# Squared-relu experts: half of each down product in three rounded passes instead of one fp32 product

**Profiler page.** The page is one execution under the profiler, slowest core; times in us unless marked ns, Lnnn a source line. Parts: engine busy times, 40 slices in busy tenths (PEclk is TensorE's granted clock), DMA queues, the critical chain, the costliest instruction groups (busy, mean ns, idle before and its releaser), DMA issues. The chain is left out here.

```text
span 1132.0 us, 18077 instructions
## 1 busy us (share of the span) xinstructions
PE 1045.5 (92%) x6180; PEld 879.3 (78%) x6180; DVE 763.1 (67%) x1344; ACT 599.5 (53%) x1059; POOL 562.3 (50%) x408
## 2 busy tenths in 40 slices
PE   5899999999999999999998989998888887999992
PEld 4788888888887888888887676664666586999992
DVE  4777764777566776657774654466687855788887
ACT  3566653666545666446662433342533235888881
POOL 1574623656335564335650256773324676755553
PEclk9999999999999999999999899999998898999996
DMA  7400440001800672000000236651300266777766
GB/s 198 52 29 1 53 41 3 19 11 33 61 2 2 223 215 84 1 1 1 1 1 1 77 98 208 209 195 56 107 1 5 100 211 214 237 236 234 233 218 212
DMA packets 45641, 109.92 MB, mean 97 GB/s; under 512 B 8519, under 2 KB 26069, under 8 KB 43504
## 3 DMA queue, kind: packets, MB, share of 16 engines
q1 hardware_dynamic: 38640, 95.46, 30.4%
q0 software_dynamic: 6912, 13.30, 3.1%
HBM read 94.27 MB, written 41.29 MB: 120 GB/s over the span
## 5 line engine op out<-in xcount | busy, mean ns | idle before, releaser
L422 POOL TENSOR_TENSOR at_prob<-at_prob,at_inv_sum 128x1024 f32<-128x1024 f32 x128 | 243.8, 1907 | 287.4 <-DVE at_inv_sum L647 287.4
L612 ACT ACTIVATE at_pt_h<-ps 128x512 fp32r<-128x512 f32 x256 | 139.1, 596 | 147.8 <-PE ps L537 147.7
L697 DVE TENSOR_TENSOR at_pt_l<-ps,at_pt_h 128x512 fp32r<-128x512 f32 x256 | 164.5, 684 | 60.6 <-ACT at_pt_h L612 60.5
L686 DVE TENSOR_REDUCE at_neg_max<-ps 128x1 f32<-128x1024 f32 x128 | 156.1, 1219 | 40.4 <-PE ps L41 40.0
L579 ACT ACTIVATE at_prob<-ps,at_neg_max 128x1024 f32<-128x1024 f32 x128 | 143.8, 1123 | 18.4 <-DVE at_neg_max L686 18.4
L537 PE MATMUL ps<-ident,at_prob 128*128 128x128 f32 x1024 | 133.0, 273 | 3.8 <-POOL at_prob L422 3.8
L537 PEld LDWEIGHTS ps<-ident,at_prob 128*128 128x128 f32 x1024 | 119.2, 140 | 20.9 <-POOL at_prob L422 4.7
L2079 POOL DMA_INDIRECT lines<-f_y,f_x_raw x96 | 96.3, 1003 | 71.8 <-ACT f_y L1995 43.7
L39 PE MATMUL ps<-at_k_h,at_q_h 128*128 128x512 f32 x256 | 108.9, 425 | 0.0
L41 PE MATMUL ps<-at_k_h,at_q_l 128*128 128x512 f32 x256 | 100.7, 393 | 0.0
L39 PE MATMUL ps<-at_pt_h,at_v_h 128*128 128x512 f32 x256 | 100.5, 392 | 0.0
(11 more groups left out here) (314 smaller groups left out, 2509.0 us busy)
## 6 DMA issues: line engine op xcount, KB each, us to landing
e_raw<-in_we SPq DMA_DIRECT2D x32, 624.0 KB, 4.1
f_cw_row<-cw SPq DMA_DIRECT2D x32, 512.0 KB, 4.4
slots<-in_empty SPq DMA_DIRECT2D x4, 3456.0 KB, 43.7
f_x_raw<-slots SPq DMA_DIRECT2D x32, 432.0 KB, 4.7
lines<-in_empty SPq DMA_DIRECT2D x3, 2048.0 KB, 32.5
f_e_raw<-in_we SPq DMA_DIRECT2D x32, 128.0 KB, 2.7
at_wq_raw<-in_wq SPq DMA_DIRECT2D x4, 512.0 KB, 3.3
at_wo_raw<-in_wo SPq DMA_DIRECT2D x4, 512.0 KB, 3.3
```

Of the source, the lines that this page charges most:

```text
L422: nc.gpsimd.tensor_tensor(prob[:, t % RING, :], prob[:, t % RING, :], inv_sum[:, t:t + 1].broadcast_to([P, T]), ALU.mult).then_inc(normed, 1)
L612: nc.scalar.activation(pt_h[:, e[1] % PT, :], turned(e[1]), ACT.Copy).then_inc(pt_high, 1)
L686: nc.vector.tensor_reduce(neg_max[:, t:t + 1], slot(n, start), AX.XY, ALU.max, negate=True).then_inc(maxed, 1)
L697: nc.vector.tensor_tensor(pt_l[:, e[1] % PT, :], turned(e[1]), pt_h[:, e[1] % PT, :].bitcast(F32), ALU.subtract).then_inc(pt_split, 1)
```

**Timings so far.**

- time of the profiled execution: 1133.82 us
- its span on the core: 1132.0 us
- TensorE matmul busy: 1045.5 us (92%)
- VectorE busy: 763.1 us (67%)
- ScalarE busy: 599.5 us (53%)
- GpSimd busy: 562.3 us (50%)
- down products, line 926, first to last start: 676.9 to 770.7 us
- TensorE busy from 700 to 740 us: 20.00 of each 20.00 us, granted clock 1.00
- VectorE and ScalarE busy from 700 to 720 us: 9.87 and 7.53 of 20.00 us

**Computes.**

```python
x_lat = x @ fc1_w.T
h = relu2(jnp.einsum('tl,eil->eti', x_lat, w1))     # relu2(x) = square(relu(x))
h = h * cw.T[:, :, None]
y_lat = jnp.einsum('eti,eli->tl', h, w2)            # the down product, summed over the experts
routed = y_lat @ fc2_w.T
shared = relu2(x @ shared_up_w.T) @ shared_down_w.T
return (shared + routed).reshape(orig_shape)
```

**Change tried.** From the fourth expert on, the first 512 tokens of each down product are made in three passes of high and low parts; the other 512 tokens stay in plain fp32. For this, the down weights are rounded and split together with the up weights (128 x 256 in place of 128 x 128 elements). ScalarE rounds the weighed activations of expert n-2 twice, once into PSUM bank 6 or 7 and once into SBUF, and VectorE subtracts the copy in PSUM to get the low part. Both do this behind their other work of step n. TensorE uses the parts at step n+1. The buffer `cw_t` moves into a row of `cw_row`.

```diff
-    DOWN_LAG, AHEAD, REFILL = 3, 2, 4
+    DOWN_LAG, HIGH_LAG, AHEAD, REFILL = 3, 2, 2, 4
+    PLAIN = 3
...
-        e_h, e_l = sb("e_h", [P, BODY, P], F32R), sb("e_l", [P, BODY, P], F32R)
+        e_h, e_l = sb("e_h", [P, BODY, 2, P], F32R), sb("e_l", [P, BODY, 2, P], F32R)
+        d_h, d_l = sb("d_h", [P, 2, BANK], F32R), sb("d_l", [P, 2, BANK], F32R)
...
+        def rounded(m):
+            return ps[:, 6 + m % 2, :].bitcast(F32R)
...
 TensorE, step n, behind the up product of expert n
-                        for b in range(NB):
-                            cols = slice(b * BANK, (b + 1) * BANK)
-                            last = nc.tensor.matmul(ps[:, 4 + b, :], e_raw[:, m, 1, :], act_of(m)[:, cols], start=first, stop=final)
-                        last.then_inc(down_done, 1)
+                        if known(it, r, DOWN_LAG + PLAIN):
+                            pe.wait_ge(act_high, down_high(n - DOWN_LAG) + 1)
+                            pe.wait_ge(act_split, down_low(n - DOWN_LAG))
+                            product(nc, ps[:, 4, :], e_h[:, m, 1, :], e_l[:, m, 1, :], d_h[:, m % 2, :], d_l[:, m % 2, :], False, final)
+                        else:
+                            nc.tensor.matmul(ps[:, 4, :], e_raw[:, m, 1, :], act_of(m)[:, 0:BANK], start=first, stop=False)
+                        nc.tensor.matmul(ps[:, 5, :], e_raw[:, m, 1, :], act_of(m)[:, BANK:], start=first, stop=final)\
+                            .then_inc(down_done, 1)
...
 ScalarE, step n, behind the relu of expert n and the high weights of expert n+2
+                    if known(it, r, HIGH_LAG + PLAIN):
+                        m = (r - HIGH_LAG) % BODY
+                        act_e.wait_ge(weighed, n - HIGH_LAG + 1)
+                        if isinstance(it, int) and n == HIGH_LAG + PLAIN:
+                            act_e.wait_ge(shared_added, NB)
+                        if known(it, r, HIGH_LAG + PLAIN + 2):
+                            act_e.wait_ge(act_split, down_low(n - HIGH_LAG - 2))
+                        nc.scalar.activation(rounded(m), act_of(m)[:, 0:BANK], ACT.Copy).then_inc(act_high, 1)
+                        act_e.wait_ge(down_done, n - HIGH_LAG - 1)
+                        nc.scalar.activation(d_h[:, m % 2, :], act_of(m)[:, 0:BANK], ACT.Copy).then_inc(act_high, 1)
...
 VectorE, step n, behind the square of expert n and the low weights of expert n+2
+                    if known(it, r, HIGH_LAG + PLAIN):
+                        m = (r - HIGH_LAG) % BODY
+                        dve.wait_ge(act_high, down_high(n - HIGH_LAG))
+                        dve.wait_ge(down_done, n - HIGH_LAG - 1)
+                        nc.vector.tensor_tensor(d_l[:, m % 2, :], act_of(m)[:, 0:BANK], rounded(m).bitcast(F32),
+                                                ALU.subtract).then_inc(act_split, 1)
```

More of the change, by code:

```diff
@@ L776, in squared_relu_experts_phase @@
         cw, total = sb("cw", [P, TT, EXP0]), sb("total", [P, TT])
-        cw_t = sb("cw_t", [EXP0, T])
+        cw_t = cw_row[0:EXP0, ROWS - 1, :]
         cw_dram = net.cw_dram[0]
@@ L801, in act_of, with down_high, down_low @@
             return act[:, (r + SH0) % RING, :]
+        def down_high(n):
+            return 2 * n + (SH0 - 2 * PLAIN + 1)
+        def down_low(n):
+            return n + (SH0 - EARLY - PLAIN + 1)
+        def rounded(m):
+            return ps[:, 6 + m % 2, :].bitcast(F32R)
         def blocks(ap):
@@ L911, in step @@
                             cols = slice(b * BANK, (b + 1) * BANK)
-                            last = product(nc, slot(1 + SH0 + r)[:, b, :], e_h[:, r, :], e_l[:, r, :],
+                            last = product(nc, slot(1 + SH0 + r)[:, b, :], e_h[:, r, 0, :], e_l[:, r, 0, :],
                                            lat_h[:, cols], lat_l[:, cols], True, True)
@@ L951, in high_weights @@
                         act_e.wait_ge(down_done, it * BODY + (r - BODY + 1))
-                    nc.scalar.activation(e_h[:, r % BODY, :], e_raw[:, r % RAW, 0, :], ACT.Copy).then_inc(e_high, 1)
+                    nc.scalar.activation(e_h[:, r % BODY, :, :], e_raw[:, r % RAW, :, :], ACT.Copy).then_inc(e_high, 1)
                 act_e.wait_ge(slot_full, 1)
@@ L993, in step @@
                         nc.scalar.activation(hi[:, :, LINEAR_PIECES[k]], raw[:, :, LINEAR_PIECES[k]], ACT.Copy).then_inc(net.linear_high, 1)
-                steps(act_e, EXP0 // BODY - 1, EXP0, step)
+                steps(act_e, EXP0 // BODY - 1, EXP0 + HIGH_LAG, step)
                 act_e.wait_ge(down_done, EXP0)
@@ L1090, in low_weights @@
                     dve.wait_ge(e_high, it * BODY + r + 1)
-                    nc.vector.tensor_tensor(e_l[:, r % BODY, :], e_raw[:, r % RAW, 0, :], e_h[:, r % BODY, :].bitcast(F32),
+                    nc.vector.tensor_tensor(e_l[:, r % BODY, :, :], e_raw[:, r % RAW, :, :], e_h[:, r % BODY, :, :].bitcast(F32),
                                             ALU.subtract).then_inc(e_split, 1)
@@ L1122, in step @@
                                                 ALU.subtract).then_inc(net.linear_split, 1)
-                steps(dve, EXP0 // BODY - 1, EXP0, step)
+                steps(dve, EXP0 // BODY - 1, EXP0 + HIGH_LAG, step)
                 for b in range(NB):
```

**Effect.** Change in run time: +0.92%.

| | before | after |
|---|---|---|
| median of 8 runs each | 1134.20 us (1133.23 to 1138.25) | 1145.24 us (1142.77 to 1151.39) |
| ratio after to before, 95% interval | | 1.0092 (1.0075 to 1.0108) |
| span of the profiled execution | 1132.0 us | 1143.5 us |

The five runs of the kernel before that were added to the first three lie near 1134 us, so its median is now lower than the 1137.98 us known ahead. The change costs 10.4 us by the ratio (0.0092 x 1134.2), 8.5 to 12.2 by its interval.

The account below looks back on a forecast made before the run. TensorE is full, but VectorE's late low part was to bind the expert steps: +4 us of stalls, +3.5 from the weight split, +1.2 at the end, sum about +9, 1147 us, range 1140.5 to 1151.

Parts of the forecast that it names:

- TensorE's own saving: Down product per expert: three passes (0.69 us) replace two plain matmuls (0.86), 0.17 us less, 5 us over 29 experts.
- The stall per step: Expert steps: TensorE waits about 0.33 us per step for VectorE's low part; period 3.26 us, +4 us over 26 steps.
- The split of the next layer's weights: VectorE's two splits in the expert stage delay the following low parts by about 2 and 1.5 us: +3.5 us.
- The end of the stage: Last expert: weighing, rounding and subtraction must come before its down product: +1.2 us.
- The rest of the program: Outside the expert stage: the forecast has no term, so no change in time.
- The total: Whole kernel: about +9 us, 1147 us; chance 0.80 of slower by over 0.2%.

**Why the prediction was right in its way and time, and where a term was off.**

**The main cause.** The changed kernel is 10.4 us slower (ratio 1.0092), and 7.7 us of that lie in the expert stage. There TensorE waits for the low part of the activations (what rounding took off them). VectorE makes it only behind the square and the low weights of a newer expert, and TensorE wants it one step later. With the same instructions but the down product one step later, the 20 steady steps fell from 66.0 to 59.8 us; with TensorE back on a plain product, while all the parts were still made, they took 62.14 us, as before the change (62.13). So in the steady steps the wait costs, and the work doesn't.

**TensorE's own saving: held.** The forecast was 0.17 us less per expert, from three passes of 0.23 us in place of two of 0.43. With the three passes reading parts that are always ready, those of the latent activations, and the making of the other parts left out, a step took 2.95 us against 3.11, 0.15 less.

**The stall per step: held in mechanism, a little small.** The forecast put the period at 3.26 us, 0.16 over the one before, from a low part that is ready 3.42 us behind the up product while TensorE arrives after 2.93. Measured: 3.30 (66.01 us for 20 steps), 0.19 over. As forecast, the shortfall is shared by two steps: stalls of 0.43 and 0.11 us, and in each a weight load that nothing hides makes the first pass 0.07 us longer (0.30 us from its start to the next, not 0.23). 0.43 + 0.11 + 2 x 0.07 = 0.68 us over two steps of 2.95, mean 3.29. The forecast had 0.67.

**The split of the next layer's weights: the term that was mis-sized.** The forecast gave it 3.5 us, since VectorE's 3.4 us and "a little less" would delay two later low parts by about 2 and 1.5 us. Moved to the first steps, where VectorE has idle time, with all else as in the change, it gave back 1.6 us (six steps from 21.53 to 19.93). The two long waits are there, and both are shorter than forecast. These rows of the changed kernel are the first passes behind them (timeline):

```profile
759.50 0.47 PE L39 MATMUL ps<-f_d_h,f_e_h 128*128 128x512 f32 x1 [1.62 <-DVE f_d_l L1141]
...
766.33 0.47 PE L39 MATMUL ps<-f_d_h,f_e_h 128*128 128x512 f32 x1 [0.71 <-DVE f_d_l L1141]
```

Counted from start to start, as the 0.43 and 0.11 above, the stalls are 1.77 and 0.88 us. The first piece of the split took 2.82 us, not 3.41. And a stall of the split takes the place of ordinary stalls that would have come: the steps around it measured 4.80, 2.94 and 3.88 us, so the middle one ran at TensorE's own pace. Where there are no ordinary stalls to replace, the split costs more: with the down product one step later, the same move gave back 3.8 us. About 1.7 of that (an estimate from a granted clock of 0.67 over 5 us) was a lower clock behind a wait of 1.9 us, which the changed kernel doesn't have: its granted clock is 1.00 from 750 to 770 us.

**The end of the stage: nearly held.** Forecast 1.2 us for weighing, rounding and subtraction ahead of the last product; measured 0.98.

**The rest of the program: left out.** The forecast put nothing there. The measured loss less the stage's is 10.4 - 7.7 = 2.7 us, and the interval of the ratio allows 0.8 to 4.5; in the two traces it is 5.2 us behind the stage, less 1.4 ahead of it. Of these 5.2 us, 4.4 lie in one stretch, the linear attention of the next layer, and much of that goes with TensorE's clock. The windows view shows it (us, then busy us and instructions of each engine, granted clock, DMA share, GB/s). Before:

```profile
783.30:914.30 131.00, 112.03 (x938) 84.69 (x939) 98.36 (x249) 46.94 (x85) 55.56 (x57) 0.93 0.20 68
```

After:

```profile
789.60:925.00 135.40, 115.61 (x939) 87.31 (x940) 98.45 (x249) 46.93 (x85) 56.34 (x58) 0.91 0.19 65
```

The same work takes 131.0 and 135.4 us at granted clocks of 0.93 and 0.91, a mix of the two levels 2.4 and 1.2 GHz. Times the clock these are 121.8 and 123.2 us, so by this estimate about 3 of the 4.4 us are the clock. The mean can't order the cases alone: over the same stretch the kernel with the later down product had 132.3 us at 0.95, and the same kernel with the early split 135.4 at 0.91, though the stage ahead of it was the shortest that made all the parts. So the length of this stretch doesn't follow how long the expert stage was or how much work it had. Nor can one trace of each tell a kernel from a run: 30 runs of the unchanged kernel alone went from 1130.47 us at a granted clock of 0.977 over the whole span to 1139.28 at 0.970. Whether the change has any part in the 2.7 us behind and ahead of the stage, and why the clock differs, stays open.

**The total: partly luck.** The forecast was about 9 us more, and 10.4 were measured. Two errors offset each other in it: a split term nearly 2 us too large, and a rest of the program that was taken as unchanged. A third brought the forecast time near: 1147 us was built on the first median of 1137.98. On the later 1134.2 the same 9 us give 1143.2, 2 us under the 1145.24 measured.

**What to carry to other kernels.**

When a faster instruction needs a new operand, follow the operand's chain from its latest input through the program order of each engine, and compare it with the time at which the consumer arrives. Before the change VectorE and ScalarE were busy for only 9.87 and 7.53 of 20 us in the steady steps, and with the added work for 13.12 and 14.41. There was room, and the change lost all the same, by 0.4 us of lateness every other step. Two remedies mended the steady steps equally (20 steps in 59.8 us with one step more of lag, 59.6 with the parts made first). Making the parts first lost more elsewhere, since everything behind them in program order inherits their waits: its first rounding waited 2.58 us with a relu behind it, and the three steps there took 15.2 us in place of 13.3. And long pieces of unrelated work belong where the engine that does them has slack against its next consumer: with the lag, moving the split from the last steps to the first gave 3.8 us.

**What the runs showed of the hardware.**

The subtraction takes its second operand from PSUM, and the traces show what that is worth. In these traces VectorE's subtractions with both inputs in SBUF stop while GpSimd's multiplication runs. First the kernel before, then the kernel after, at the split of the next layer's weights (timeline):

```profile
751.03 2.37 POOL L1023 TENSOR_TENSOR f_act<-f_act,f_cw_row 128x1024 f32<-128x1024 f32 x1 [0.74 <-DVE f_act L1058]
751.07 3.41 DVE L1121 TENSOR_TENSOR shared_l<-raw,shared_h 128x1024 fp32r<-128x1024 f32 x1
```

```profile
753.71 2.50 POOL L1048 TENSOR_TENSOR f_act<-f_act,f_cw_row 128x1024 f32<-128x1024 f32 x1 [0.76 <-DVE f_act L1083]
753.88 0.68 DVE L1141 TENSOR_TENSOR f_d_l<-f_act,ps 128x512 fp32r<-128x512 f32 x1
754.48 2.82 DVE L1152 TENSOR_TENSOR shared_l<-raw,shared_h 128x1024 fp32r<-128x1024 f32 x1
```

The split ends 1.08 us behind the end of GpSimd's multiplication in the first (754.48 and 753.40) and 1.09 us in the second (757.30 and 756.21), however long it had been listed as running: it did its work only then. That is also why it was 0.6 us shorter after the change. A smaller subtraction fits: in the kernel with the later down product, two of the low weights (128x256) listed with 1.51 and 1.56 us both ended 0.29 us behind the multiplication. The low part with its operand in PSUM ran beside the same multiplication in its usual 0.68 us. The reverse is seen too: GpSimd's multiplication went from 2.37 to 2.50 us as the low weights that start just ahead of it went from 0.28 to 0.42. In the kernel with the later down product the low weights more often met GpSimd at work, and took 0.95 us in the mean in place of 0.43 (677 to 772 us), which had enough slack in the steady steps. The Trainium skill, SBUF — State Buffer, section "SBUF: two separate sides", says the same: the port pair that the two engines share is an exclusive lock held for a whole instruction, and a VectorE instruction with two SBUF inputs needs it against a GpSimd instruction that reads SBUF. These rows agree.
